# Second expert bias of an attention + mixture-of-experts block: spread in fp32 and added by VectorE out of PSUM

## The chip, the cores and the metric

The kernel runs on one core of one Trainium2 chip. The metric is the device time of one execution in microseconds (us), taken as the median of several runs. Beside it there is one profiled execution, whose span, instruction times and waits are quoted below. Engines are named as the profile does: PE is TensorE's matmuls, PEld its weight loads, DVE is VectorE, ACT is ScalarE, POOL is GpSimd, SP is SyncE; a name with a q (DVEq) is that engine's sequencer, which handles register loads, register arithmetic, waits and branches.

## What is computed

The block takes x of shape [16, 256, 128] in fp32 (4096 tokens of 128 numbers). It makes six modulation vectors from a small input c, runs a linear-attention layer on the normalised tokens, adds it to x, normalises again and runs a mixture of 8 experts on every token, of which only the best one counts:

```python
h = _layernorm(x, axis=-1) * (1 + cb) + sb
x_flat = h.reshape(-1, D)
router_probs = softmax(x_flat @ gate_w)
expert_idx, expert_w = argmax(router_probs), max(router_probs)
for e in range(8):
    h = gelu(x_flat @ w1[e] + b1[e])          # 128 -> 512
    y = h @ w2[e] + b2[e]                      # 512 -> 128
    out = out + where(expert_idx == e, expert_w, 0)[:, None] * y
x = x + gb * out
```

The second expert bias is b2, of shape [8, 128] in fp32. It is the only part of the computation that the change concerns.

## The kernel before, in words

The work has two stages that overlap. In the first stage the 16 batches of 256 tokens pass through a software pipeline of nine steps, one batch entering per turn; the turns are numbered 0 to 23. Turns 8 to 15 are a hardware loop, the others are unrolled. The last step of a batch writes its tokens as rows into a table in HBM, sorted by expert, each row with the normalised token, its gate vector, its residual x, its weight and its number.

The second stage works on 39 tiles of 128 rows, each of one expert only. SP fetches a tile from the table into one of 12 buffers `got`. PE transposes it (L1059), multiplies it with the expert's first matrix in four chunks (L1073, function `up`), ACT applies gelu with the bias b1 (L565, `hidden`), PE multiplies the result with the second matrix (L1085, `down`), DVE scales the product and adds the residual (`tile`), and POOL scatters the 128 rows to the output (L478, `scatter`). Tiles 0 and 1 are finished within turns 22 and 23, tiles 2 to 11 in unrolled code after the turns, tiles 12 to 35 in a hardware loop of two laps of 12, and tiles 36 to 38 in unrolled code again. While tiles 2 to 5 are finished, DVE also works out the plan of the later tiles (`plan_late`), on which SP waits before it fetches tile 10.

Nothing plans the order of the work: it is written out by hand for each engine, and semaphores hold the engines together. Three parts of it matter here.

**DVE.** For each tile j it first runs `weights(j + 3)`: it waits until PE has finished `up(j)`, reads the expert number of tile j + 3 out of SBUF into a register (`value_load`, L965), and copies that expert's first matrix into one of three buffers (L966). Then `tile(j)` runs: it waits for PE's product (`y_ready`) and for the scatter of three tiles before (`stored`), writes the row numbers (`dst_no`, L974), scales the product by weight and gate out of PSUM (`scaled`, L976), waits for that, and adds the residual (`res`, L979). `weights` ends with tile 35's turn, so tiles 36 to 38 have no such copy.

**PE.** For each step it transposes tile j + 1, runs `up(j)` and then `down(j - 1)`. `up` waits for the copied matrix (`w1_done`), `down` for the gelu (`actT_done`) and for one of two PSUM buffers `y_ps` to be free: this is when DVE has finished `scaled` two tiles before (`sum_done`). `down` ends with one more matmul (L1087) that adds the bias: a [128, 128] tile of ones in bf16 times the expert's column block of `b2_rows`.

**b2.** SP loads b2 as [8, 128] (L345). POOL clears `b2_rows`, which is [128, 1024] in bf16, and splits b2 into three bf16 parts whose sum is the fp32 value (L444 to L454, semaphore `b2_step`). SP waits for the parts and moves them into the first three rows of `b2_rows` (L356 to L359, `b2_moved`), so that the product of ones with `b2_rows` gives b2 in every row of the tile. PE waits for them once, in turn 21 (L1187).

Of the kernel before, what the change touches and what calls it, by code (L numbers as in the profile page):

```python
# [20 lines left out]
BF16 = mybir.dt.bfloat16  # L21
# [6 lines left out]
P = 128  # L28
# [17 lines left out]
PAIR = 2  # L46
# [76 lines left out]
def adaln_block(nc, x, Wq, Wk, Wv, Wu, Wo, gate_w, w1, b1, w2, b2, c, wmod, out):  # L123
# [4 lines left out]
    with ctx:  # L128
# [29 lines left out]
        w2_sb = sb("w2_sb", [P, EXPERTS * FF])  # L158
        b1_in = sb("b1_in", [EXPERTS * CH, P])
        b1T = sb("b1T", [P, EXPERTS * CH])  # L160
        b2_in = sb("b2_in", [EXPERTS, D])
        b2_rest = sb("b2_rest", [EXPERTS, 2, D])
        b2_part = sb("b2_part", [EXPERTS, 3, D], BF16)
        b2_rows = sb("b2_rows", [P, EXPERTS * D], BF16)
        c_in = sb("c_in", [BATCHES, D])
        c_tanh = sb("c_tanh", [P, BATCHES])
        c_twice = sb("c_twice", [P, BATCHES])
# [80 lines left out]
        tT = sb("tT", [P, TRI, P])  # L248
        w1_tile = sb("w1_tile", [P, TRI, FF])
        actT = sb("actT", [P, TRI, FF])  # L250
        scaled = sb("scaled", [P, PAIR, D])
        res = sb("res", [P, TRI, D])

# [25 lines left out]

        c_loaded, wmod_loaded, w_loaded = sem("c_loaded"), sem("wmod_loaded"), sem("w_loaded")  # L280
        gate_loaded, b1_loaded, b2_loaded = sem("gate_loaded"), sem("b1_loaded"), sem("b2_loaded")
        experts_loaded, b2_moved = sem("experts_loaded"), sem("b2_moved")
        x_loaded = [sem(f"x_loaded{b}") for b in X_FIRST]
        mod_stored = sem("mod_stored")
        gate_spread = [sem(f"gate_spread{g}") for g in range(GROUPS)]
        gate2_spread = [sem(f"gate2_spread{g}") for g in range(GROUPS)]

        consts = sem("consts")
        b2_step, b1T_ready, b1T_done = sem("b2_step"), sem("b1T_ready"), sem("b1T_done")
        wT_ready, wT_done = sem("wT_ready"), sem("wT_done")  # L290
        cT_ready, c_tanh_done, c_step = sem("cT_ready"), sem("c_tanh_done"), sem("c_step")
        mod_ready, mod_step, mod_done = sem("mod_ready"), sem("mod_step"), sem("mod_done")
# [23 lines left out]
        w1_first_done = sem("w1_first_done")  # L316
        tT_ready, tT_done = sem("tT_ready"), sem("tT_done")
        hid_ready, actT_done = sem("hid_ready"), sem("actT_done")
        y_ready, sum_done, res_done = sem("y_ready"), sem("sum_done"), sem("res_done")
        dst_done = sem("dst_done")  # L320
        stored = [sem(f"stored{s}") for s in range(TRI)]

# [7 lines left out]
        @block.sync  # L330
        def _(sp):
            def load_x(g):
                first, end = X_FIRST[g], (X_FIRST + (BATCHES,))[g + 1]
                sp.dma_start(x_sb[:, first:end, :, :].rearrange("p b t d -> p b (t d)"),
                             x_b[first:end].rearrange("b p t d -> p b (t d)")).then_inc(x_loaded[g], 16)

            sp.dma_start(c_in[:, :], c).then_inc(c_loaded, 16)
            sp.dma_start(wmod_sb[:, :], wmod).then_inc(wmod_loaded, 16)
            load_x(0)
            for n, w in enumerate((Wv, Wu, Wo)):  # L340
                sp.dma_start(w_in[:, 2 + n, :], w).then_inc(w_loaded, 16)
            for g in range(1, 4):
                load_x(g)
            sp.dma_start(gate_sb[:, :], gate_w).then_inc(gate_loaded, 16)
            sp.dma_start(b2_in[:, :], b2).then_inc(b2_loaded, 16)  # L345
            sp.dma_start(b1_in[:, :], b1.rearrange("e (ch f) -> (e ch) f", ch=CH)).then_inc(b1_loaded, 16)

            sp.wait_ge(mod_done, 2)
            sp.dma_start(mod_dram, mod_rows[:, :, :].rearrange("b j d -> b (j d)")).then_inc(mod_stored, 16)
            sp.wait_ge(mod_stored, 16)  # L350
            for g in range(GROUPS):
                sp.dma_start(gateB[:, g * GROUP:(g + 1) * GROUP, :],
                             mod_dram[g * GROUP:(g + 1) * GROUP, 0:D].partition_broadcast(P)).then_inc(gate_spread[g], 16)
            load_x(4)

            sp.wait_ge(b2_step, 6)  # L356
            for n in range(3):
                sp.dma_start(b2_rows[n:n + 1, :].rearrange("o (e f) -> o e f", e=EXPERTS),
                             b2_part[:, n, :]).then_inc(b2_moved, 16)  # L359

            def turn(t):
                if at(t, FETCH_TURN):
                    for s in range(RING):
                        sp.wait_ge(scattered[s], 16 * (T * len(range(s, EARLY_BATCHES, RING)) + 1))
                    sp.wait_ge(plan_done, 1)
                if t.loop is None and t.first >= FETCH_TURN:
                    for j in range((t.first - FETCH_TURN) * FETCHES, min((t.first - FETCH_TURN + 1) * FETCHES, EARLY)):
                        fetch(j, j)
                if t.live(5):
                    sp.wait_ge(x2_done, t.b(5) + 1)  # L370
                for g in range(GROUPS):
                    if at(t, GATE2_TURN + g // 2):
                        sp.dma_start(gate2B[:, g * GROUP:(g + 1) * GROUP, :],
                                     mod_dram[g * GROUP:(g + 1) * GROUP, D:2 * D].partition_broadcast(P)).then_inc(gate2_spread[g], 16)
                if t.live(6):

                    if t.loop is not None:
                        load_expert(t.b(8))
            def fetch(j, s):

                row = sp.value_load(first_i[0:1, bass.ds(j, 1)], min_val=0, max_val=EXPERTS * TOKENS - P)
                sp.dma_start(got[:, s, :].bitcast(U32), table[bass.ds(row, P), :]).then_inc(fetched[s], 16)

            def load_expert(e):

                sp.dma_start(w1_sb[:, bass.ds(e * FF, FF)], w1[bass.ds(e, 1)].rearrange("o d f -> d (o f)")).then_inc(experts_loaded, 16)
                sp.dma_start(w2_sb[:, bass.ds(e * FF, FF)].rearrange("p (ch d) -> p ch d", ch=CH),
                             w2[bass.ds(e, 1)].rearrange("o (ch f) d -> f (o ch) d", ch=CH)).then_inc(experts_loaded, 16)

            turns(sp, turn)  # L390


            for s in range(RING):
                sp.wait_ge(scattered[s], 16 * (T * (BATCHES // RING) + 1))
            sp.wait_ge(plan_done, 2)
            for j in range(EARLY, LOADS):
                fetch(j, j)
            with sp.Fori(1, TILES // LOADS) as lap:
                for s in range(LOADS):
                    sp.wait_ge(res_done, LOADS * (lap - 1) + s + 1)  # L400
                    fetch(LOADS * lap + s, s)
            for j in range(TILES // LOADS * LOADS, TILES):
                sp.wait_ge(res_done, j - LOADS + 1)
                fetch(j, j % LOADS)

        @block.gpsimd
        def _(pool):
# [25 lines left out]
            for lo, hi in ((0, EARLY), (EARLY, TILES)):  # L433
# [6 lines left out]
                           allow_small_or_imprecise_dtypes=True).then_inc(consts, 1)  # L440
            nc.gpsimd.iota(token_no[:, :, :], [[SEQ, BATCHES], [1, T]], base=0, channel_multiplier=T,
                           allow_small_or_imprecise_dtypes=True).then_inc(consts, 1)

            nc.gpsimd.memset(b2_rows[:, :], 0.0).then_inc(b2_step, 1)  # L444
            pool.wait_ge(b2_loaded, 16)
            nc.gpsimd.tensor_copy(b2_part[:, 0, :], b2_in[:, :]).then_inc(b2_step, 1)
            pool.wait_ge(b2_step, 2)
            nc.gpsimd.tensor_tensor(b2_rest[:, 0, :], b2_in[:, :], b2_part[:, 0, :], ALU.subtract).then_inc(b2_step, 1)
            pool.wait_ge(b2_step, 3)
            nc.gpsimd.tensor_copy(b2_part[:, 1, :], b2_rest[:, 0, :]).then_inc(b2_step, 1)  # L450
            pool.wait_ge(b2_step, 4)
            nc.gpsimd.tensor_tensor(b2_rest[:, 1, :], b2_rest[:, 0, :], b2_part[:, 1, :], ALU.subtract).then_inc(b2_step, 1)
            pool.wait_ge(b2_step, 5)
            nc.gpsimd.tensor_copy(b2_part[:, 2, :], b2_rest[:, 1, :]).then_inc(b2_step, 1)  # L454


            def clear_table():

# [202 lines left out]
        def _(dve):  # L661
# [306 lines left out]
            def tile(j, k, s, lap):  # L968

                got_j = got[:, k, :]  # L970
                dve.wait_ge(y_ready, j + 1)
                if not (isinstance(j, int) and j < TRI):
                    dve.wait_ge(stored[s], 16 * lap)
                nc.vector.tensor_tensor(dst_no[:, s:s + 1], got_j[:, ROW_TOK:ROW_TOK + 1], skip[:, bass.ds(j, 1)],  # L974
                                        ALU.add).then_inc(dst_done, 1)
                nc.vector.scalar_tensor_tensor(out=scaled[:, k % PAIR, :], in0=y_ps[:, k % PAIR, :], scalar=got_j[:, ROW_W:ROW_W + 1],  # L976
                                               in1=got_j[:, ROW_G:ROW_G + D], op0=ALU.mult, op1=ALU.mult).then_inc(sum_done, 1)
                dve.wait_ge(sum_done, j + 1)
                nc.vector.tensor_tensor(res[:, s, :], scaled[:, k % PAIR, :], got_j[:, ROW_X:ROW_X + D], ALU.add).then_inc(res_done, 1)  # L979
# [50 lines left out]
        def _(pe):  # L1030
# [46 lines left out]
            def down(j, k, s):  # L1077

                e = expert_of(j)
                pe.wait_ge(actT_done, j + 1)  # L1080
                if not (isinstance(j, int) and j < PAIR):
                    pe.wait_ge(sum_done, j - PAIR + 1)
                y = y_ps[:, k % PAIR, :]
                for ch in range(CH):
                    nc.tensor.matmul(y, actT[:, s, ch * P:(ch + 1) * P], w2_sb[:, bass.ds(e * FF + ch * D, D)], start=(ch == 0), stop=False)  # L1085

                nc.tensor.matmul(y, ones[:, :], b2_rows[:, bass.ds(e * D, D)], start=False, stop=True).then_inc(y_ready, 1)  # L1087

            def turn(t):
                if t.live(2):  # L1090
# [92 lines left out]
                for j in range(DRAIN_TILES):  # L1183
                    if at(t, TILE_TURN + j):
                        transpose_rows(j + 1, j + 1, (j + 1) % TRI, 0)
                        if j == 1:
                            pe.wait_ge(b2_moved, 48)  # L1187
                            pe.wait_ge(experts_loaded, 16 * 2 * EXPERTS)
                        if j == 2:
                            pe.wait_ge(x2_done, BATCHES)  # L1190
# [52 lines left out]
```

## Time and profile before

| what | us |
|---|---|
| median of 3 runs | 206.17 (205.18 to 206.32) |
| the profiled execution's own time | 206.41 |
| its span, first to last instruction | 204.7 |
| PE busy in the span | 174.6 |
| DVE busy in the span | 146.3 |

The span is the part of the execution that the profile shows; the profiled execution's own time has 1.7 us more around it. Busy time counts instructions that do arithmetic or move weights; register loads, waits and branches of a sequencer are not in it, so an engine can be held by its sequencer without showing as busy. The mean granted TensorE clock of the execution is 0.974 of full speed.

### The profile page before, as it was taken

The page shows a single profiled execution, that of the slowest core. Times are in us where ns is not written, and L with a number is a line of the kernel's source. Part 1 is how long each engine was busy: PE and PEld are TensorE (multiplying, and loading weights), DVE is VectorE, ACT ScalarE, POOL GpSimd, SP SyncE. Part 2 cuts the span into 40 slices and gives each one's busy share as a digit, 9 for nine tenths or more (in the row PEclk, how much of TensorE's full clock was granted, in tenths as well). Part 3 has the DMA queues.
Part 4 walks back from the last instruction along what each step waited for, and adds up shares of the span by engine and source line. Part 5 has one row for each costly group of instructions (what it writes and reads, how often), then busy time and mean ns, then how long its engine had stood idle before and what let it go on. Part 6 is the DMA issues. An engine that isn't in the chain of part 4 may idle for free.

```text
span 204.7 us, 6233 instructions
## 1 busy us (share of the span) xinstructions
PE 174.6 (85%) x1313; PEld 148.7 (73%) x1314; DVE 146.3 (72%) x813; ACT 141.3 (69%) x461; POOL 109.6 (54%) x172
## 2 busy tenths in 40 slices
PE   0878888899999999999676889999999999999800
PEld 0644556677777777777566679799999999999700
DVE  1785799989999999899977889665646546556310
ACT  2235756899999999998687846566676766767400
POOL 8212383337665666665874667654635445445430
PEclk9999999999999999999978999999999999999975
DMA  5618487305555455522783233277666454200000
GB/s 161 192 42 225 148 290 141 88 2 182 183 180 179 142 180 180 181 81 95 245 263 100 77 116 111 74 188 196 187 173 170 140 144 115 68 25 30 15 0 0
DMA packets 22297, 27.17 MB, mean 133 GB/s; under 512 B 2727, under 2 KB 18737, under 8 KB 22272
## 3 DMA queue, kind: packets, MB, share of 16 engines
q1 hardware_dynamic: 18240, 16.75, 30.1%
q0 software_dynamic: 3744, 10.01, 13.7%
q8 instruction: 9, 0.15, 0.3%
q14 instruction: 16, 0.13, 0.3%
q10 hardware_dynamic: 288, 0.13, 0.2%
HBM read 16.85 MB, written 10.48 MB: 134 GB/s over the span
## 4 chain that ended last, share of the span: by engine, by line
PE 41%; DVE 21%; ACT 17%; issue 9%; DMA 4%; POOL 2%; DVEq 1%; SPq 1%; ACTq 0%; POOLq 0%
PE ps L1073 14%; PE ps L1085 13%; ACT xn L583 3%; PE ps L1125 3%; ACT hT L600 2%; ACT h2T L627 2%; DMA wmod_sb<-in_L_wmod_dram 2%; ACT xn L605 2%; PE ps L1059 2%; DVE err L740 2%; ACT k_sb L589 1%; PE ps L1116 1%; ACT v_sb L590 1%; DVE gated L901 1%; PE ps L1102 1%
## 5 line engine op out<-in xcount | busy, mean ns | idle before, releaser
L565 ACT ACTIVATE actT<-ps,b1T 128x128 f32<-128x128 f32 x156 | 44.7, 367 | 26.3 <-PE ps L1073 25.4
L478 POOL DMA_INDIRECT out_dram<-res,dst_no x39 | 38.7, 991 | 33.7 <-DVE res L979 23.3
L1073 PE MATMUL ps<-tT,w_tile 128*128 128x128 f32 x312 | 43.3, 281 | 0.3 <-DVE w_tile L966 0.3
L1085 PE MATMUL ps<-w_sb,actT 128*128 x312 | 41.9, 277 | 1.1 <-DVE scaled L976 0.7
L523 POOL DMA_INDIRECT row_table<-rows,row_no x32 | 32.3, 1009 | 19.7 <-POOL rows L513 9.0
L1085 PEld LDWEIGHTS ps<-w_sb,actT 128*128 128x128 f32 x312 | 37.9, 192 | 2.5 <-issue 2.4
L1073 PEld LDWEIGHTS ps<-tT,w_tile 128*128 128x128 f32 x312 | 39.3, 196 | 0.5 <-issue 0.4
L966 DVE COPY w_tile<-w_sb 128x512 f32 x36 | 15.5, 431 | 19.3 <-PE ps L1073 12.3
L488 POOL TENSOR_TENSOR gain<-silu_u,inv 128x256 f32<-128x256 f32 x16 | 10.0, 626 | 23.4 <-DVE inv L752 23.4
L583 ACT ACTIVATE xn<-x_sb,shift,inv 128x128 f32<-128x128 f32 (+1 forms) x32 | 14.0, 488 | 2.9 <-DVE shift L889 2.7
L1125 PE MATMUL ps<-wkvuT,hT 128*128 128x384 f32 x32 | 14.2, 528 | 1.5 <-ACT hT L600 1.3
L605 ACT ACTIVATE xn<-x_sb,shift,inv 128x128 f32<-128x128 f32 x32 | 14.4, 516 | 0.0
L1161 PE MATMUL ps<-wkvuT,hT 128*128 128x384 f32 x32 | 13.6, 509 | 0.0
L974 DVE TENSOR_TENSOR dst_no<-got,skip 128x1 uint32<-128x1 f32 x39 | 6.2, 160 | 10.2 <-PE ps L1087 6.0
L976 DVE SCALAR_TENSOR_TENSOR scaled<-ps,got 128x128 f32<-128x128 f32 x39 | 13.4, 343 | 0.0
L979 DVE TENSOR_TENSOR res<-scaled,got 128x128 f32<-128x128 f32 x39 | 11.6, 297 | 1.3
L1102 PE MATMUL ps<-v_sb,k_sb 128*128 128x128 f32 x64 | 11.1, 296 | 1.3 <-ACT v_sb L590 0.5
L558 ACT ACTIVATE tT<-ps 128x128 f32<-128x128 f32 x39 | 11.3, 290 | 1.2 <-PE ps L1059 1.2
L1170 PEld LDWEIGHTS ps<-ident_gate,h2T 128*128 128x128 f32 x64 | 9.6, 193 | 3.6 <-ACT h2T L627 0.7
L1102 PEld LDWEIGHTS ps<-v_sb,k_sb 128*128 128x128 f32 x64 | 8.3, 190 | 4.6 <-ACT v_sb L590 3.9
L1155 PE MATMUL ps<-kv_sb,qT 128*128 128x128 f32 x64 | 10.8, 291 | 0.8 <-DVE kv_sb L826 0.7
L1059 PE MATMUL ps<-ident_gate,got 128*128 128x128 f32 x39 | 11.0, 281 | 0.5 <-DMA got<-row_table 0.4
(184 smaller groups left out, 419.4 us busy)
## 6 DMA issues: line engine op xcount, KB each, us to landing
got<-row_table SPq DMA_DIRECT2D x39, 193.0 KB, 2.7
w_sb<-in_L_ffn_w_dram SPq DMA_DIRECT2D x16, 256.0 KB
row_table<-got POOLq DMA_DIRECT2D x4, 386.0 KB, 3.7
gateB<-mod_rows SPq DMA_DIRECT2D x4, 256.0 KB, 5.2
x_sb<-in_L_attn_x_dram SPq DMA_DIRECT2D x1, 1024.0 KB, 8.4
gate2B<-mod_rows SPq DMA_DIRECT2D x4, 256.0 KB, 5.1
out_dram<-res,dst_no POOLq DMA_INDIRECT x39
x_sb<-in_L_attn_x_dram SPq DMA_DIRECT2D x1, 512.0 KB, 4.8
```

The lines of the kernel that those rows point to most:

```text
L478: nc.gpsimd.indirect_dma_start(out=out_rows, out_offset=bass.IndirectOffsetOnAxis(ap=dst_no[:, s:s + 1], axis=0), in_=res[:, s, :], in_off ...
L523: nc.gpsimd.indirect_dma_start(out=table, out_offset=bass.IndirectOffsetOnAxis(ap=row_no[:, s, n:n + 1], axis=0), in_=rows[:, s, n, :].bit ...
L565: last = nc.scalar.activation(actT[:, s, ch * P:(ch + 1) * P], hid_ps[:, k % PAIR, ch * P:(ch + 1) * P], ACT.Gelu, bias=b1T[:, bass.ds(e * ...
L583: nc.scalar.activation(xn[:, s % PAIR, n, :], x_sb[:, bass.ds(b, 1), n, :].rearrange("p o d -> p (o d)"), ACT.Identity, scale=inv[:, ip, L ...
L605: nc.scalar.activation(xn2[:, s % PAIR, n, :], x2_sb[:, s, n, :], ACT.Identity, scale=inv[:, ip, LN2_LO + n:LN2_LO + n + 1], bias=shift[:, ...
L966: nc.vector.tensor_copy(w1_tile[:, s, :], w1_sb[:, bass.ds(e * FF, FF)]).then_inc(w1_done, 1)
L1059: nc.tensor.transpose(tT_ps, got[:, k, ROW_H:ROW_H + D], ident[:, :]).then_inc(tT_ready, 1)
L1073: last = nc.tensor.matmul(hid_ps[:, k % PAIR, ch * P:(ch + 1) * P], w1_tile[:, s, ch * P:(ch + 1) * P], tT[:, s, :], start=True, stop=True)
L1085: nc.tensor.matmul(y, actT[:, s, ch * P:(ch + 1) * P], w2_sb[:, bass.ds(e * FF + ch * D, D)], start=(ch == 0), stop=False)
L1102: last = nc.tensor.matmul(kv_ps, k_sb[:, s % PAIR, n, :], v_sb[:, s % PAIR, n, :], start=(n == 0), stop=(n == T - 1))
L1125: nc.tensor.matmul(kvu_ps[:, 0, :], hT[:, s % PAIR, 0:P], wkvuT[:, :], start=True, stop=True)
L1161: nc.tensor.matmul(kvu_ps[:, 1, :], hT[:, s % PAIR, P:2 * P], wkvuT[:, :], start=True, stop=True).then_inc(kvu_ready, 1)
```

## The change

b2 is no longer split into bf16 parts. `b2_rows` becomes an fp32 tile [128, 1024], filled by one DMA that reads b2 once for each of the 128 partitions (512 KB in all). SP issues that DMA at the beginning of turn 16, before it waits for that turn's batch; the small load, POOL's six instructions, SP's wait for them and the three moves are gone. PE's matmul with ones and its wait for `b2_moved` are gone, so the last of the four L1085 matmuls signals `y_ready`. `tile(j)` on DVE reads the tile's expert number into a register, waits for the product, and adds the expert's block of `b2_rows` to it out of PSUM into a new SBUF tile `y_sb`; `scaled` reads `y_sb` and waits for it (`y_done`). PE's wait for a free PSUM buffer is now for `y_done` instead of `sum_done`.

```diff
-        b2_in = sb("b2_in", [EXPERTS, D])
-        b2_rest = sb("b2_rest", [EXPERTS, 2, D])
-        b2_part = sb("b2_part", [EXPERTS, 3, D], BF16)
-        b2_rows = sb("b2_rows", [P, EXPERTS * D], BF16)
+        b2_rows = sb("b2_rows", [P, EXPERTS * D])
...
+        y_sb = sb("y_sb", [P, PAIR, D])
...
-            sp.dma_start(b2_in[:, :], b2).then_inc(b2_loaded, 16)
...
-            sp.wait_ge(b2_step, 6)
-            for n in range(3):
-                sp.dma_start(b2_rows[n:n + 1, :].rearrange("o (e f) -> o e f", e=EXPERTS),
-                             b2_part[:, n, :]).then_inc(b2_moved, 16)
-
             def turn(t):
+                if at(t, 2 * STEPS):
+                    sp.dma_start(b2_rows[:, :].rearrange("p (e d) -> p e d", e=EXPERTS), b2.partition_broadcast(P)).then_inc(b2_loaded, 16)
...
-            nc.gpsimd.memset(b2_rows[:, :], 0.0).then_inc(b2_step, 1)
-            pool.wait_ge(b2_loaded, 16)
-            nc.gpsimd.tensor_copy(b2_part[:, 0, :], b2_in[:, :]).then_inc(b2_step, 1)
...
             def tile(j, k, s, lap):
 
                 got_j = got[:, k, :]
+                e = dve.value_load(expert_i[0:1, bass.ds(j, 1)], min_val=0, max_val=EXPERTS - 1)
                 dve.wait_ge(y_ready, j + 1)
+                if isinstance(j, int) and j == 0:
+                    dve.wait_ge(b2_loaded, 16)
+                nc.vector.tensor_tensor(y_sb[:, k % PAIR, :], y_ps[:, k % PAIR, :], b2_rows[:, bass.ds(e * D, D)], ALU.add).then_inc(y_done, 1)
                 if not (isinstance(j, int) and j < TRI):
                     dve.wait_ge(stored[s], 16 * lap)
                 nc.vector.tensor_tensor(dst_no[:, s:s + 1], got_j[:, ROW_TOK:ROW_TOK + 1], skip[:, bass.ds(j, 1)],
                                         ALU.add).then_inc(dst_done, 1)
-                nc.vector.scalar_tensor_tensor(out=scaled[:, k % PAIR, :], in0=y_ps[:, k % PAIR, :], scalar=got_j[:, ROW_W:ROW_W + 1],
+                dve.wait_ge(y_done, j + 1)
+                nc.vector.scalar_tensor_tensor(out=scaled[:, k % PAIR, :], in0=y_sb[:, k % PAIR, :], scalar=got_j[:, ROW_W:ROW_W + 1],
                                                in1=got_j[:, ROW_G:ROW_G + D], op0=ALU.mult, op1=ALU.mult).then_inc(sum_done, 1)
...
                 if not (isinstance(j, int) and j < PAIR):
-                    pe.wait_ge(sum_done, j - PAIR + 1)
+                    pe.wait_ge(y_done, j - PAIR + 1)
                 y = y_ps[:, k % PAIR, :]
                 for ch in range(CH):
-                    nc.tensor.matmul(y, actT[:, s, ch * P:(ch + 1) * P], w2_sb[:, bass.ds(e * FF + ch * D, D)], start=(ch == 0), stop=False)
-
-                nc.tensor.matmul(y, ones[:, :], b2_rows[:, bass.ds(e * D, D)], start=False, stop=True).then_inc(y_ready, 1)
+                    last = nc.tensor.matmul(y, actT[:, s, ch * P:(ch + 1) * P], w2_sb[:, bass.ds(e * FF + ch * D, D)], start=(ch == 0), stop=(ch == CH - 1))
+                last.then_inc(y_ready, 1)
...
-                            pe.wait_ge(b2_moved, 48)
```

## Rows read from the trace of the kernel before

**Rows 1.** The page, part 1: busy us (share of the span) xinstructions.

```profile
PE 174.6 (85%) x1313; PEld 148.7 (73%) x1314; DVE 146.3 (72%) x813; ACT 141.3 (69%) x461; POOL 109.6 (54%) x172
```

**Rows 2.** Chain that ended last, loop of tiles: start us, us, what.

```profile
184.69 0.06 PE ps L1087
184.74 0.12 PE ps L1059
184.86 0.89 PE ps L1073 x8
185.75 0.89 PE ps L1085 x8
```

**Rows 3.** DVE in the loop, timeline: start us, us, engine, line, what [idle <-releaser].

```profile
174.62 0.43 DVE L966 COPY w_tile<-w_sb 128x512 f32 x1 [0.55 <-PE ps L1073]
175.07 0.16 DVE L974 TENSOR_TENSOR dst_no<-got,skip 128x1 uint32<-128x1 f32 x1
175.15 0.34 DVE L976 SCALAR_TENSOR_TENSOR scaled<-ps,got 128x128 f32<-128x128 f32 x1
175.53 0.29 DVE L979 TENSOR_TENSOR res<-scaled,got 128x128 f32<-128x128 f32 x1
176.37 0.43 DVE L966 COPY w_tile<-w_sb 128x512 f32 x1 [0.55 <-PE ps L1073]
```

**Rows 4.** SP's queue, timeline: start us, us, what.

```profile
15.67 4.09 SPq L358 DMA_DIRECT2D b_rows<-b_part  x3
27.76 7.37 SPq L373 DMA_DIRECT2D gate2B<-mod_rows  x4
...
82.97 0.38 SPq L387 DMA_DIRECT2D w_sb<-in_L_ffn_w_dram  x1
94.91 5.36 SPq L382 DMA_DIRECT2D got<-row_table  x5
```

**Rows 5.** The page, part 6: DMA issues, KB each, median us to landing.

```profile
gate2B<-mod_rows SPq DMA_DIRECT2D x4, 256.0 KB, 5.1
```

**Rows 6.** POOL at the start, timeline.

```profile
16.58 1.27 POOL L467 TENSOR_TENSOR wo_gate<-woT,gateB 128x512 f32<-128x512 f32 x1 [5.29 <-DMA gateB<-mod_rows]
```

**Rows 7.** Line L965, 173 to 176 us: duration ns min/median/max, first and last start.

```profile
L965 DVEq FUSED_REGOPS  x4: 57/124/190, 173.8 to 176.0; - x4
L965 DVEq TENSOR_LOAD <-expert_i x2: 301/308/314, 173.9 to 175.6; - x2
```

**Rows 8.** Groups of instructions, line L826: busy us, mean ns of one.

```profile
L826 DVE TENSOR_TENSOR kv_sb<-ps,head_mask 128x128 f32<-128x128 f32 x16 | 4.5, 281 | 0.0
```

**Rows 9.** DVE in the unrolled tiles 0 to 11, timeline.

```profile
116.52 0.15 DVE L974 TENSOR_TENSOR dst_no<-got,skip 128x1 uint32<-128x1 f32 x1
...
128.72 0.16 DVE L974 TENSOR_TENSOR dst_no<-got,skip 128x1 uint32<-128x1 f32 x1 [0.87 <-DMA out_dram<-res,dst_no]
...
135.74 0.43 DVE L966 COPY w_tile<-w_sb 128x512 f32 x1 [0.45 <-issue]
...
136.53 0.29 DVE L979 TENSOR_TENSOR res<-scaled,got 128x128 f32<-128x128 f32 x1
137.27 0.43 DVE L966 COPY w_tile<-w_sb 128x512 f32 x1 [0.45 <-issue]
...
142.10 0.29 DVE L979 TENSOR_TENSOR res<-scaled,got 128x128 f32<-128x128 f32 x1
```

**Rows 10.** DVE at the end of the loop and of the tiles, timeline.

```profile
189.25 0.29 DVE L979 TENSOR_TENSOR res<-scaled,got 128x128 f32<-128x128 f32 x1
...
194.68 0.29 DVE L979 TENSOR_TENSOR res<-scaled,got 128x128 f32<-128x128 f32 x1
```

**Rows 11.** Windows: stretch, us, busy us (x) of PE, PEld, DVE, ACT, POOL, clock, DMA, GB/s.

```profile
10.00:20.00 10.00, 7.97 (x29) 4.75 (x28) 6.79 (x37) 4.37 (x13) 2.36 (x5) 1.00 0.47 119
...
100.00:105.00 5.00, 3.18 (x21) 2.08 (x20) 4.83 (x34) 4.60 (x12) 4.20 (x7) 1.00 0.83 246
105.00:109.00 4.00, 3.96 (x24) 3.89 (x24) 2.63 (x20) 2.92 (x8) 1.83 (x4) 0.57 0.75 231
```

More of the change, by code:

```diff
@@ L281, in adaln_block @@
         gate_loaded, b1_loaded, b2_loaded = sem("gate_loaded"), sem("b1_loaded"), sem("b2_loaded")
-        experts_loaded, b2_moved = sem("experts_loaded"), sem("b2_moved")
+        experts_loaded = sem("experts_loaded")
         x_loaded = [sem(f"x_loaded{b}") for b in X_FIRST]
@@ L288, in adaln_block @@
         consts = sem("consts")
-        b2_step, b1T_ready, b1T_done = sem("b2_step"), sem("b1T_ready"), sem("b1T_done")
+        b1T_ready, b1T_done = sem("b1T_ready"), sem("b1T_done")
         wT_ready, wT_done = sem("wT_ready"), sem("wT_done")
@@ L318, in adaln_block @@
         hid_ready, actT_done = sem("hid_ready"), sem("actT_done")
-        y_ready, sum_done, res_done = sem("y_ready"), sem("sum_done"), sem("res_done")
+        y_ready, y_done, sum_done, res_done = sem("y_ready"), sem("y_done"), sem("sum_done"), sem("res_done")
         dst_done = sem("dst_done")
@@ L442, in _ @@
                            allow_small_or_imprecise_dtypes=True).then_inc(consts, 1)
-            nc.gpsimd.memset(b2_rows[:, :], 0.0).then_inc(b2_step, 1)
-            pool.wait_ge(b2_loaded, 16)
-            nc.gpsimd.tensor_copy(b2_part[:, 0, :], b2_in[:, :]).then_inc(b2_step, 1)
[L447 to L454, printed above, removed]
             def clear_table():
```

## The prediction

> **What bounds the kernel now.** I read the busy times first. PE has the most, 85%, and DVE has 72% [rows 1]; that alone does not say who sets the pace of the tiles. The chain of work that ended last does: in the loop it is nothing but PE. One tile is 0.06 us of the matmul with ones, 0.12 of transpose, 0.89 of `up` and 0.89 of `down`, 1.96 us in all [rows 2]. So the edit takes 0.06 us per tile off the engine that sets the pace.
>
> Then I looked at how much room DVE has inside 1.96 us, in its timeline [rows 3]. The four instructions of a tile are busy for about 1.2 us. But there is a second kind of gap: between the start of `res` at 175.53 and the next copy of a matrix at 176.37 lie 0.84 us, of which `res` fills 0.29 and 0.55 is idle, put down to PE. PE had long finished that product, so it is not PE. It is the register load of the expert number: on DVE's sequencer the load at 175.6 follows right behind the start of `res`, takes 0.31 us, and register arithmetic of up to 0.19 us at a time follows it before the copy can go [rows 7]. The reader should see that a load costs about 0.84 us from the instruction ahead of it to the instruction that needs it, and that busy time shows none of it. The change adds a second such load to every tile.
>
> **The parts that cost nothing.** At the start POOL loses six instructions and SP a 4 KB load and three moves. POOL then waits 5.29 us for `gateB` before its next instruction [rows 6], so its six instructions were covered. SP's moves end at 19.76, and its next issue is at 27.76 [rows 4]. If those covers were gone, at most the moves' 4.09 us would be won. PE's dropped wait was for these same moves, and stands in turn 21, behind the expert loads and the first fetches.
>
> The new DMA of 512 KB goes behind the last expert load, which SP has issued by 83.35; SP's next issue is at 94.91 [rows 4]. Four issues of 256 KB took 7.37 us together, waits included, and each landed after 5.1 us [rows 4, 5]. Twice the size bounds the new one between one such issue (1.8 us) and two (3.7 us), and its landing between 5.1 and 10.2 us: it is over by 97.3 at the latest, and the first reader, tile 0's step, is at 116.52 [rows 9]. If the 11.6 us of cover were gone, the first fetch would come up to 3.7 us later. I take 0 for all of this. `dst_no` and the wait for `stored` move behind the sum; they lie beside it, since `scaled` needs the sum anyway.
>
> **PE.** It loses 0.06 us per tile, 39 times 0.06 = 2.3 us if PE stays the bound. It waits for `y_done`, which comes before `scaled` instead of behind it.
>
> **DVE, per tile in the loop.** I walk the path of one tile with nothing to wait for from outside.
> - From the start of `res` to the copy: 0.84, as now [rows 3].
> - From the copy to the sum: the same steps, a register load, arithmetic and a wait folded into it. The load can start when the copy is handed over, so the copy's 0.43 lies beside it, as `res` lies beside the load now. I take 0.84 again. Lower bound 0.74, as in the unrolled tiles, where j is a constant (136.53 to 137.27 [rows 9]); upper bound 0.94, one more register step of 0.1.
> - From the sum to `scaled`: the sum reads PSUM and SBUF at 128x128 in fp32, as the product in L826 does, 0.281 us [rows 8]; `scaled`, which also reads PSUM, takes 0.34 [rows 3]. These are the bounds; L826 is the nearer, being the same operation type with two tensors. A dependent instruction starts 0.03 to 0.04 behind its source (175.49 to 175.53 [rows 3]). Together 0.31.
> - From `scaled` to `res`: 0.38 as now [rows 3]. Reading SBUF in place of PSUM may change 0.34; the bounds are 0.29, which is `res`, and 0.34 [rows 3], and since the scalar operand stays I take 0.34.
>
> The sum is 0.84 + 0.84 + 0.31 + 0.38 = 2.37 us, with bounds 2.22 and 2.53. PE's new need is 1.90. **DVE becomes the bound**, and PE waits for `w1_done` and `y_done`, being at most two tiles ahead. What stands behind DVE's new wait for `y_done` are `scaled`, `res` and the next load; POOL's scatter waits for `res`.
>
> On the size of `scaled` the Trainium skill, Perfetto Trace Analysis, "Optimizing Scalar/DVE Operations", gives an access overhead on DVE of about 60 ns for SBUF and 125 ns for PSUM. By that `scaled` would lose 65 ns, an estimate from that page, and the loop's 24 tiles 1.6 us. The rows do not bear it out: L826 with an operand in PSUM takes 0.281 [rows 8], and `res` with both in SBUF takes 0.29 [rows 3].
>
> **The sum over the tiles.**
> - Tiles 0 to 11, unrolled. From the copy to `res` a tile now takes 0.79 (135.74 to 136.53 [rows 9]); it will take 0.74 + 0.31 + 0.38 = 1.43, so 0.64 more. DVE runs without waiting through tiles 0 to 8 (its idle time between them is the load), but for tile 4, where it stands 0.87 us until an earlier scatter has landed [rows 9]; the later arrival absorbs that. Tiles 0 to 4: 5 x 0.64 - 0.87 = 2.3. This also delays the plan, and with it tile 10's fetch, by 2.3 us, but DVE itself is later still by then. Tiles 5 to 8: 4 x 0.64 = 2.6. Tiles 9 to 11 took 142.10 - 136.53 = 5.57 [rows 9], at PE's pace; a full unrolled tile will be 0.74 + 1.43 = 2.17, three 6.5, so 0.9 more. Together 5.8.
> - The loop, 24 tiles: now 189.25 - 142.10 = 47.15 [rows 9, 10]; then 24 x 2.37 = 56.9. That is 9.7 more.
> - Tiles 36 to 38 have no copy: 1.43 each, 4.3, against 194.68 - 189.25 = 5.4 now [rows 10]; PE has by then its last product ready in time. That is 1.1 less.
>
> The total is 5.8 + 9.7 - 1.1 = 14.4 us. Behind `res` of tile 38 all stays. On the profiled execution's 206.41 that gives 220.8; the median shown is 0.24 lower, so I forecast **220.6**.
>
> **Rivals.** *The load is hidden, and the kernel gets faster.* If DVE's sequencer ran on while `scaled` and `res` wait for their sources, the load for the next copy would be over when `res` starts. Only the load behind the copy would be left in a tile, and the path would be 0.84 + 0.31 + 0.38 and some 0.2 until the copy, about 1.7 us, under PE's 1.90. The place is the register load in front of each copy; it decides where DVE's path falls below 1.90. Then the loop wins 24 x 0.06 = 1.4 us, the early tiles lose about 0.2, and the time is 205.0. Against it: `res` itself has waited for `scaled` until 175.49, and the load is not seen until 175.6, behind the start of `res`; the idle 0.55 repeats in both tiles shown [rows 3, 7]. The rule that would make it so is in the Trainium skill, Perfetto Trace Analysis, "DVE / Act Engine Instruction": once an instruction is pushed into the wait queue, the sequencer is ready for the next one. By that rule the load would stand before 175.53, and the trace does not agree. I give it 0.07.
>
> *The clock falls.* A PE that waits part of each tile may lose its clock: the stretch from 105 to 109 ran at 0.57, behind one in which PE was busy 3.18 of 5 us [rows 11]. At the lower level, 1.2 GHz, a tile needs 2 x 1.90 = 3.8 us, and the loop alone 24 x 1.4 = 34 us more, about 255 in all. Against it: PE will be busy 1.90 of each 2.37 us, and the stretch from 10 to 20 with 7.97 of 10 us ran at 1.00 [rows 11]. I give it 0.03.
>
> *Both pull level.* Part of the added path hides (the load overlaps more than I see, and the loop ends at some 1.95 to 2.0 per tile). Time 205.5 to 207. For it speaks only that no row shows this load behind this copy; 0.03.
>
> **The numbers.** The forecast has 0.87. A difference of 0.5%, about 1 us, is what a measurement of this kernel can tell from none. Within the forecast, 2.22 per tile takes 24 x 0.15 = 3.6 off in the loop and 0.4 in the unrolled tiles, so 216.5; 2.53 adds 3.8 and about 0.7, and if tile 4's wait is not absorbed 0.9, so 226. The range is 216.5 to 226; the rivals, 0.13, are left out. Faster is the first rival, 0.07; the same the third, 0.03; slower the rest, 0.90.
>
> **What would show it.** Right: in the chain that ended last the loop is DVE's `res`, register load, copy, register load, sum, `scaled`, with hardly any PE; the copy-to-sum distance is near 0.84 with about 0.4 idle behind the copy; `res` to `res` is near 2.37; PE has about 0.5 us idle per tile, ended by DVE; the clock stays at 1.00. The sum's own time near 0.28 and `scaled` near 0.34 check the two sizes. Wrong: the period of the loop at 1.90 with PE in the chain, a load that starts before `res`, or a granted clock below 1 between 140 and 200.

## The result, and the profile after

| | before | after |
|---|---|---|
| median, us | 205.94 (205.18 to 206.32, 4 runs) | 223.78 (223.00 to 223.89, 4 runs) |
| span of the profiled execution, us | 204.7 | 222.1 |
| mean granted clock | 0.974 | 0.964 |

After takes 1.0863 times as long, interval 1.0821 to 1.0905: 17.8 us more in the median; the span of the profiled execution grew by 17.4. The forecast was 220.6, and its range, 216.5 to 226.0, holds the result.

The page of after, part 1 (busy us, share of the span, instructions), beside [rows 1]:

```profile
PE 182.7 (82%) x1274; PEld 150.8 (68%) x1275; DVE 158.2 (71%) x852; ACT 141.7 (64%) x461; POOL 106.8 (48%) x166
```

DVE is busy 12 us longer, about what 39 sums of 0.29 us account for (11.4), and its share of the span has even fallen, from 72 to 71%. PE still shows the most. Going by this line alone one would look for the bound on PE. The chain of waits says otherwise. Here it is for one tile of the loop, in after (start us, us, what), beside [rows 2]:

```profile
184.09 0.07 DVE res L965
184.20 0.31 DVEq L946
184.55 0.19 DVEq L946
...
184.93 0.08 DVE w_tile L947
185.04 0.30 DVEq L952
185.38 0.19 DVEq L952
...
185.78 0.08 DVE y_sb L956
...
185.99 0.15 DVE dst_no L959
186.14 0.33 DVE scaled L962
186.50 0.07 DVE res L965
```

PE does not appear in it. "DVEq" is DVE's own sequencer: L946 is the register load ahead of the copy, L952 the new one ahead of the sum, and each shows twice, 0.31 us for the load and 0.19 us for the longest of its register steps. Of the 2.41 us from `res` to `res`, 1.0 us are these four pieces, and the copy, which is 0.43 us long, appears with 0.08 only, because the second load starts 0.11 us behind the copy's start, and the load with its steps outlasts the copy.

DVE's timeline of after (start us, us, engine, line, what, idle before and its releaser) shows the same tile, beside [rows 3], with places from the early tiles, the loop and the last tile, beside [rows 9, 10]:

```profile
125.37 0.29 DVE L956 TENSOR_TENSOR y_sb<-ps,b_rows 128x128 f32<-128x128 f32 x1 [0.83 <-issue]
...
157.27 0.29 DVE L965 TENSOR_TENSOR res<-scaled,got 128x128 f32<-128x128 f32 x1
158.35 0.43 DVE L947 COPY w_tile<-w_sb 128x512 f32 x1 [0.80 <-issue]
...
178.68 0.29 DVE L965 TENSOR_TENSOR res<-scaled,got 128x128 f32<-128x128 f32 x1
180.03 0.43 DVE L947 COPY w_tile<-w_sb 128x512 f32 x1 [1.05 <-issue]
...
184.09 0.29 DVE L965 TENSOR_TENSOR res<-scaled,got 128x128 f32<-128x128 f32 x1
184.93 0.43 DVE L947 COPY w_tile<-w_sb 128x512 f32 x1 [0.55 <-issue]
185.78 0.29 DVE L956 TENSOR_TENSOR y_sb<-ps,b_rows 128x128 f32<-128x128 f32 x1 [0.42 <-issue]
185.99 0.15 DVE L959 TENSOR_TENSOR dst_no<-got,skip 128x1 uint32<-128x1 f32 x1
186.11 0.35 DVE L962 SCALAR_TENSOR_TENSOR scaled<-y_sb,got 128x128 f32<-128x128 f32 x1
186.50 0.29 DVE L965 TENSOR_TENSOR res<-scaled,got 128x128 f32<-128x128 f32 x1
187.33 0.43 DVE L947 COPY w_tile<-w_sb 128x512 f32 x1 [0.55 <-issue]
...
212.18 0.29 DVE L965 TENSOR_TENSOR res<-scaled,got 128x128 f32<-128x128 f32 x1
```

In the loop, from 184.09 on, the four steps of the forecast can be read off as distances between starts: `res` to copy 0.84, copy to sum 0.85 here (0.76 in two tiles of three), sum to `scaled` 0.33, `scaled` to `res` 0.39. That makes 2.31 us for most tiles. Over the whole loop, from `res` of tile 11 at 149.77 to that of tile 35 at 207.44, it is 57.67 / 24 = 2.40, since some tiles take longer in the sequencer: behind 157.27 the copy comes after 1.08 us (the load alone took 556 ns there, against 306 as a rule), and behind 178.68, where the lap branches, after 1.35.

The sequencer's records for one load in after, L946 (duration ns min/median/max, first and last start), beside [rows 7]:

```profile
L946 DVEq FUSED_REGOPS  x2: 57/124/190, 184.1 to 184.5; - x2
L946 DVEq TENSOR_LOAD <-expert_i x1: 313/313/313, 184.2 to 184.2; - x1
L946 DVEq SEQ_ASSERT  x1: 23/23/23, 184.8 to 184.8; - x1
```

The price is not the load alone. Behind its 0.31 us stand a register step of 190 ns and an assertion that the number lies between 0 and 7, with some 35 to 45 ns between the pieces. None of this counts as busy. The groups of after (busy us, mean ns of one, then idle time before them and what ended it) show it as idle time:

```profile
L1059 PE MATMUL ps<-tT,w_tile 128*128 128x128 f32 x312 | 45.4, 287 | 6.9 <-DVE w_tile L947 4.7
...
L947 DVE COPY w_tile<-w_sb 128x512 f32 x36 | 15.5, 430 | 19.6 <-issue 10.5
L956 DVE TENSOR_TENSOR y_sb<-ps,b_rows 128x128 f32<-128x128 f32 x39 | 11.4, 292 | 15.8 <-issue 12.0
...
L962 DVE SCALAR_TENSOR_TENSOR scaled<-y_sb,got 128x128 f32<-128x128 f32 x39 | 14.0, 359 | 0.0
```

The sum takes 292 ns and nothing in its own time is surprising. What counts is the idle time ahead of it, 15.8 us, of which 12.0 ended by "issue", that is, by DVE's own sequencer. PE now waits 4.7 us for DVE's copy at L1059, where before it waited 0.3. PE's idle time in the loop is 57.67 - 53.56 = 4.1 us, or 0.17 per tile, less than the half microsecond that the prediction named as a sign: the eight matmuls of a step now spread over 0.98 us instead of 0.89, and a wait shows only beyond the modelled end of the matmul ahead of it. The starts show it better: between two tiles' first matmuls at L1059 lie 2.40 us (185.51 and 187.91). The window over the loop, beside [rows 11] (stretch, us, busy us of PE, PEld, DVE, ACT and POOL, clock, DMA share, GB/s):

```profile
149.77:207.44 57.67, 53.56 (x407) 47.61 (x408) 33.55 (x120) 31.68 (x119) 24.08 (x24) 1.00 0.30 86
```

The clock stayed at 1.00, the upper of its two levels. PE shows 53.56 us busy of 57.67 for the same 24 tiles that took it 47.15 before; DVE shows 58%, and sets the pace.

The start cost nothing, as forecast. SP's queue in after, beside [rows 4]:

```profile
83.46 0.36 SPq L355 DMA_DIRECT2D b_rows<-in_L_ffn_b_dram  x1
94.79 4.10 SPq L376 DMA_DIRECT2D got<-row_table  x4
```

The 512 KB DMA takes SP 0.36 us and landed after 5.6 us, and the first fetch goes out at 94.79, where it was 94.91. POOL's `wo_gate` starts at 16.43, where it was 16.58 [rows 6]. The first copy of a tile in turn 22 starts at 116.07, where it was 116.11, so everything that is late is late behind that point.

### The profile page after: what moved, and what is told of

Same layout as the page of the kernel before. It is cut to its first block, busy times and chain, and to the rows that moved or that the text cites. A ratio compares the mean times of both kernels' runs of the same rounds, so it can differ in the third digit from the quotient of the medians.

```text
span 222.1 us, 6280 instructions
## 1 busy us (share of the span) xinstructions
PE 182.7 (82%) x1274; PEld 150.8 (68%) x1275; DVE 158.2 (71%) x852; ACT 141.7 (64%) x461; POOL 106.8 (48%) x166
## 4 chain that ended last, share of the span: by engine, by line
DVE 36%; ACT 15%; issue 15%; DVEq 14%; PE 12%; DMA 2%; POOL 1%; SPq 0%; ACTq 0%; POOLq 0%
DVEq L946 7%; DVE scaled L962 6%; DVE w_tile L947 5%; DVEq L952 5%; DVE y_sb L956 3%; ACT xn L564 3%; DVE res L965 2%; DVE dst_no L959 2%; PE ps L1110 2%; ACT h2T L608 2%; ACT hT L581 2%; ACT xn L586 2%; DMA wmod_sb<-in_L_wmod_dram 2%; DVE err L721 2%; ACT k_sb L570 1%
## 5 line engine op out<-in xcount | busy, mean ns | idle before, releaser
L1059 PE MATMUL ps<-tT,w_tile 128*128 128x128 f32 x312 | 45.4, 287 | 6.9 <-DVE w_tile L947 4.7
L1059 PEld LDWEIGHTS ps<-tT,w_tile 128*128 128x128 f32 x312 | 39.0, 195 | 13.4 <-issue 8.6
L1071 PE MATMUL ps<-w_sb,actT 128*128 x312 | 45.1, 288 | 0.6 <-ACT actT L546 0.5
L1071 PEld LDWEIGHTS ps<-w_sb,actT 128*128 128x128 f32 x312 | 38.6, 194 | 2.6 <-issue 1.4
L947 DVE COPY w_tile<-w_sb 128x512 f32 x36 | 15.5, 430 | 19.6 <-issue 10.5
L956 DVE TENSOR_TENSOR y_sb<-ps,b_rows 128x128 f32<-128x128 f32 x39 | 11.4, 292 | 15.8 <-issue 12.0
L962 DVE SCALAR_TENSOR_TENSOR scaled<-y_sb,got 128x128 f32<-128x128 f32 x39 | 14.0, 359 | 0.0
L965 DVE TENSOR_TENSOR res<-scaled,got 128x128 f32<-128x128 f32 x39 | 11.5, 294 | 1.3
L1087 PE MATMUL ps<-v_sb,k_sb 128*128 128x128 f32 x64 | 11.1, 296 | 1.6 <-ACT v_sb L571 0.7
```

Source lines behind the costliest of these rows:

```text
L947: nc.vector.tensor_copy(w1_tile[:, s, :], w1_sb[:, bass.ds(e * FF, FF)]).then_inc(w1_done, 1)
L956: nc.vector.tensor_tensor(y_sb[:, k % PAIR, :], y_ps[:, k % PAIR, :], b2_rows[:, bass.ds(e * D, D)], ALU.add).then_inc(y_done, 1)
L1059: last = nc.tensor.matmul(hid_ps[:, k % PAIR, ch * P:(ch + 1) * P], w1_tile[:, s, ch * P:(ch + 1) * P], tT[:, s, :], start=True, stop=True)
L1071: last = nc.tensor.matmul(y, actT[:, s, ch * P:(ch + 1) * P], w2_sb[:, bass.ds(e * FF + ch * D, D)], start=(ch == 0), stop=(ch == CH - 1))
L1087: last = nc.tensor.matmul(kv_ps, k_sb[:, s % PAIR, n, :], v_sb[:, s % PAIR, n, :], start=(n == 0), stop=(n == T - 1))
```

## Where the 17.4 us are

`res` of a tile in after, less `res` of the same tile in before, is how late DVE is by then:

| tile | before | after | late by | forecast |
|---|---|---|---|---|
| 0 | 116.97 | 118.05 | 1.1 | 0.6 |
| 4 | 129.17 | 132.63 | 3.5 | 2.3 |
| 8 | 136.53 | 142.75 | 6.2 | 4.9 |
| 11 | 142.10 | 149.77 | 7.7 | 5.8 |
| 35 | 189.25 | 207.44 | 18.2 | 15.5 |
| 38 | 194.68 | 212.18 | 17.5 | 14.4 |

The loop adds 10.5 us (forecast 9.7), the tail gives back 0.7 (forecast 1.1), and the largest miss, 1.9 us, lies in tiles 0 to 11.

## The experiments

The theory is that of the prediction: the register load that the third step needs sits in DVE's instruction stream, cannot be hidden there, and lifts DVE's path over PE's 1.90; the sum itself would fit. The rivals are that the sum and its place in the chain cost the time, that DVE's later arrival costs it through other engines, or that something at the start does. The load-only run, the run without the load, the version with kept registers and the one that loads a tile ahead shared one chip with before at 206.33 (205.15 to 207.56); the other four shared another with before at 206.03 (204.94 to 207.41). Ratios are to the before of the same chip; tile times are from one profiled execution of each.

**The load alone, bias still on PE.** The kernel before, with the register load put into `tile` and its value not used:

```diff
 got_j = got[:, k, :]
+e = dve.value_load(expert_i[0:1, bass.ds(j, 1)], min_val=0, max_val=EXPERTS - 1)
 dve.wait_ge(y_ready, j + 1)
```

> The kernel before with the second register load alone: tile(j) reads the expert number into a register ahead of its wait for PE, and nothing uses it; the bias stays on PE. Theory (the register load on DVE's sequencer is the larger part of the cost): a tile's path on DVE becomes 0.84 (res to copy) + 0.76 (copy to dst_no, behind the load) + 0.08 + 0.38 = 2.06 us, over PE's 1.96, so the loop gains 24 x 0.1 = 2.4 us, and each early tile some 0.4, about 3 together: 210 to 213 against 205.9. Rival A (the third step itself, the sum and its wait, is the cost): 206. Rival B (the sequencer runs ahead and hides the load): 206.

Measured: 213.59, 1.0337 times before (1.0319 to 1.0356). DVE's timeline in the loop:

```profile
177.01 0.29 DVE L980 TENSOR_TENSOR res<-scaled,got 128x128 f32<-128x128 f32 x1
177.85 0.43 DVE L966 COPY w_tile<-w_sb 128x512 f32 x1 [0.55 <-PE ps L1074]
178.75 0.16 DVE L975 TENSOR_TENSOR dst_no<-got,skip 128x1 uint32<-128x1 f32 x1 [0.47 <-PE ps L1088]
...
179.20 0.29 DVE L980 TENSOR_TENSOR res<-scaled,got 128x128 f32<-128x128 f32 x1
```

`res` to copy is 0.84, as before the edit; copy to `dst_no` is now 0.90, where it was 0.45 in [rows 3]; the period is 2.19 here and 2.11 to 2.13 in most tiles. The idle 0.47 is put down to PE's L1088, but that matmul started at 178.21 with 0.22 us to run, while DVE's sequencer was busy with the load and its steps until 178.55. A load whose value nobody uses costs 7.3 us in the median. In the profiled execution it is 8.0: 2.9 by tile 11, 6.2 in the loop, and 1.1 given back in the tail. That is above the range expected: copy to `dst_no` took 0.82 in most tiles where 0.76 was expected, and the loop's mean was 2.224.

**The third step without the load.** The kernel after, where the sum reads the columns of expert 0 for every tile:

```diff
-nc.vector.tensor_tensor(y_sb[...], y_ps[...], b2_rows[:, bass.ds(e * D, D)], ALU.add)
+nc.vector.tensor_tensor(y_sb[...], y_ps[...], b2_rows[:, 0:D], ALU.add)
```

with the load above it taken out.

> The changed kernel without the second register load: the sum takes expert 0's block of b2 for every tile, so the choice of the bias row is left out; the three steps, the wait for the sum and the missing matmul with ones stay. Theory (load): the path is 0.84 + 0.34 (copy to sum) + 0.33 + 0.39 = 1.90 us, level with PE's 1.90; early tiles cost some 0.27 more each, the loop 0.06 less: 205 to 208 against 223.8. Rival A (the third step is the cost): 217 to 224, as most of the loss stays.

Measured: 206.72, 1.0022 (0.9987 to 1.0056), no difference that can be told. Its DVE timeline:

```profile
172.38 0.28 DVE L955 TENSOR_TENSOR y_sb<-ps,b_rows 128x128 f32<-128x128 f32 x1
...
172.70 0.35 DVE L961 SCALAR_TENSOR_TENSOR scaled<-y_sb,got 128x128 f32<-128x128 f32 x1
173.09 0.29 DVE L964 TENSOR_TENSOR res<-scaled,got 128x128 f32<-128x128 f32 x1
173.92 0.43 DVE L947 COPY w_tile<-w_sb 128x512 f32 x1 [0.54 <-PE ps L1058]
174.26 0.28 DVE L955 TENSOR_TENSOR y_sb<-ps,b_rows 128x128 f32<-128x128 f32 x1
```

The sum follows its copy after 0.34, that is, it overlaps the copy's end. The path is 0.84 + 0.34 + 0.32 + 0.39 = 1.89, which is PE's own 1.90, and a tile takes 1.88 in most places.

The two runs explain each other. Where the loop of before caught up after a stall, DVE went from `res` to `res` in 1.64 to 1.65, so it had some 0.3 us to spare. Here is such a place in before:

```profile
160.44 0.29 DVE L979 TENSOR_TENSOR res<-scaled,got 128x128 f32<-128x128 f32 x1
...
162.08 0.29 DVE L979 TENSOR_TENSOR res<-scaled,got 128x128 f32<-128x128 f32 x1
...
163.72 0.29 DVE L979 TENSOR_TENSOR res<-scaled,got 128x128 f32<-128x128 f32 x1
```

The third step adds 0.24 (1.88), the load alone 0.48 (2.12), both 0.67 (2.31). On DVE's path they nearly add up (0.72 against 0.67); in the time they don't, 0.4 and 7.3 us against 17.8, because the first 0.3 us of either is free.

**Both loads, without the range check.** The kernel after, where each of the two loads fills a register without the assertion (in the kernel a helper that both call, written out here):

```diff
-e = dve.value_load(expert_i[0:1, bass.ds(j, 1)], min_val=0, max_val=EXPERTS - 1)
+r = dve.alloc_register()
+dve.reg_load(r, expert_i[0:1, bass.ds(j, 1)])
+e = dve.snap(r, min_val=0, max_val=EXPERTS - 1)
+dve.free_register(r)
```

> The changed kernel with both register loads of a tile, but without the range check behind each (the program's value_load adds a test that the number lies in 0 to 7). Theory (a load's price is half the load and half the test behind it): res to copy 0.57 as the kept version shows, copy to sum about 0.5, sum to scaled 0.33, scaled to res 0.39, 1.79 us, under PE's 1.90, so 205 to 208 although the number of loads is the change's. Rival (the load from SBUF itself is the price, the test is beside it): 2.2 us or more per tile in the loop, 216 to 224.

Measured: 207.60, 1.0069 (1.0041 to 1.0097). The sequencer's records behind the load, and then the chain of waits in the loop:

```profile
L947 DVEq FUSED_REGOPS  x3: 74/74/74, 165.3 to 169.8; - x3
L947 DVEq MOVE  x3: 36/36/36, 165.9 to 170.3; - x3
```

```profile
164.84 0.11 PE ps L1053
164.94 0.89 PE ps L1067 x8
165.84 0.89 PE ps L1079 x8
166.73 0.11 PE ps L1053
```

The load itself is unchanged at 0.31. What follows it shrinks to one step of 74 ns ahead of the copy, and ahead of the sum to one of 36 ns and the step of 57 ns that waits for PE; `res` to copy falls from 0.84 to 0.57, copy to sum from 0.76 or 0.85 to 0.55 and more. The path is 1.84 where nothing delays it (the loop's mean is 1.94), and the chain is back on PE over long stretches, transposes and products of 0.11, 0.89 and 0.89 us. The profiled execution took 206.27, and of the 17.6 us by which its span is shorter than that of after, 11.1 lie in the loop, 57.67 against 46.54. The version keeps the sum, both loads and the changed start; against before they cost 1.6 us all together.

**One load per tile, its value kept.** Six registers hold the number from `weights(j + 3)` until `tile(j + 3)`; tiles 0 to 2, for which no such call goes ahead, load their own. There is no range check either (helpers written out here):

```diff
+kept = [dve.alloc_register(f"expert{n}") for n in range(2 * TRI)]
 def weights(j, s, n):
...
-    e = dve.value_load(expert_i[0:1, bass.ds(j, 1)], min_val=0, max_val=EXPERTS - 1)
+    dve.reg_load(kept[n % 6], expert_i[0:1, bass.ds(j, 1)])
+    e = dve.snap(kept[n % 6], min_val=0, max_val=EXPERTS - 1)
 def tile(j, k, s, lap):
...
-    e = dve.value_load(expert_i[0:1, bass.ds(j, 1)], min_val=0, max_val=EXPERTS - 1)
+    e = dve.snap(kept[k % 6], min_val=0, max_val=EXPERTS - 1)
```

> The changed kernel, with the expert number that weights(j) loads kept in one of six registers until tile(j) needs it, so that each tile has one register load instead of two; all else as in the change. Theory (load): as without the load, plus a register step or two: 1.90 to 2.0 us per tile in the loop, 206 to 209. Rival A (the third step): 217 to 224.

Measured: 205.59, 0.9959 (0.9932 to 0.9986). Of the versions that leave out nothing of the computation it has the lowest median, though only 0.4% below before; what it drops is the range check. DVE's timeline:

```profile
169.11 0.29 DVE L978 TENSOR_TENSOR res<-scaled,got 128x128 f32<-128x128 f32 x1
169.68 0.43 DVE L958 COPY w_tile<-w_sb 128x512 f32 x1 [0.28 <-issue]
170.12 0.29 DVE L969 TENSOR_TENSOR y_sb<-ps,b_rows 128x128 f32<-128x128 f32 x1
...
170.45 0.35 DVE L975 SCALAR_TENSOR_TENSOR scaled<-y_sb,got 128x128 f32<-128x128 f32 x1
```

`res` to copy is 0.57. Copy to sum is 0.44 here, of which 0.1 is a wait for PE, whose product ended at 169.97; in the tile before it is 0.34. With nothing to wait for, DVE's path would be 0.57 + 0.34 + 0.32 + 0.39 = 1.62. The loop takes 1.888 per tile, and its chain is PE's.

**The same with the check back behind the one load.**

```diff
-dve.reg_load(kept[n % 6], expert_i[0:1, bass.ds(j, 1)])
+dve.reg_mov(kept[n % 6], dve.value_load(expert_i[0:1, bass.ds(j, 1)], min_val=0, max_val=EXPERTS - 1))
```

> The version with kept registers and one load per tile, with the range check put back behind that one load. Theory (load and test): res to copy 0.84 to 0.9, copy to sum 0.44, sum to scaled 0.33, scaled to res 0.39, 2.0 to 2.06 us, a little over PE's 1.90: 207 to 211. Rival (the gain of the kept version came from the missing second load alone): 205 to 207.

Measured: 209.98, 1.0190 (1.0137 to 1.0243). DVE's timeline:

```profile
168.21 0.29 DVE L978 TENSOR_TENSOR res<-scaled,got 128x128 f32<-128x128 f32 x1
169.07 0.43 DVE L958 COPY w_tile<-w_sb 128x512 f32 x1 [0.57 <-issue]
169.41 0.28 DVE L969 TENSOR_TENSOR y_sb<-ps,b_rows 128x128 f32<-128x128 f32 x1
```

`res` to copy is back at 0.86, copy to sum stays 0.34, and the path is 1.91, level with PE's 1.90. In the loop most tiles take that; the mean is 2.01. So the check once per tile, with the register move that this version needs beside it, costs some 4 us in the median against the version above. In the two profiled executions it is 6.5 us, and most of it lies ahead of the loop: `res` of tile 0 comes at 119.56 and that of tile 11 at 147.46, against 116.88 and 142.58. The loop adds 2.9, and the tail gives back 1.3. The time lies in the range expected partly by luck: the path was expected at 2.0 to 2.06 and came out at 1.91, and the loss ahead of the loop was not expected. Why the first tile loses 2.7 us was not taken apart.

**The load one tile ahead, behind the copy.** The kept version, where `weights(j)` loads the number for its next call after it has issued its copy:

```diff
 nc.vector.tensor_copy(w1_tile[:, s, :], w1_sb[:, bass.ds(e * FF, FF)]).then_inc(w1_done, 1)
+dve.reg_load(kept[(n + 1) % 6], expert_i[0:1, bass.ds(j + 1, 1)])
```

> As the version with kept registers, and from tile 11 on the one load that is left is issued a tile ahead, right behind the copy and beside it, so that no load stands between res and the next copy (but once a lap). Theory (load): res to copy about 0.3, copy to sum 0.7, sum to scaled 0.33, scaled to res 0.39, 1.72 us, under PE's 1.90; the loop runs at PE's pace without the ones, 24 x 0.06 = 1.4 us less than before, the early tiles about 1 more: 204 to 207. If the time stays over 210, something other than the loads holds DVE's path.

Measured: 206.01, 0.9980 (0.9957 to 1.0004). The copy could start as soon as 0.21 behind `res`, the loop took 1.857 per tile and its chain is PE alone; but `res` of tile 11 came at 145.01, against 142.58 in the kept version. Of these 2.4 us, 1.7 were there at tile 0 already (118.54 against 116.88), for a reason that was not taken apart; then PE stood 0.66 for the fetch of tile 10, and DVE 1.61 in that tile for an earlier scatter. PE is the bound already, so DVE's shorter path brings nothing that shows: from tile 27 on a tile takes 1.90 here too, and the mean is lower because DVE entered the loop late and caught up.

**PE's part alone.** The kernel before without the matmul with ones:

```diff
-nc.tensor.matmul(y, ones[:, :], b2_rows[:, bass.ds(e * D, D)], start=False, stop=True).then_inc(y_ready, 1)
+last.then_inc(y_ready, 1)
```

> The kernel before without the matmul with ones, so that the second bias is left out; nothing is added on DVE. Theory: PE's tile falls from 1.96 to 1.90, so the loop and the tiles at PE's pace give 30 x 0.06 = 1.7 us: 203.5 to 205 against 206.2. Rival (PE's time for that matmul was covered by something else): 206.

Measured: 203.36, 0.9897 (0.9841 to 0.9954). The loop took 45.64 against 47.15, 1.5 us less, and per tile 1.902 against 1.964. That is the 0.06 of [rows 2], and it is what moving the bias off PE can bring in the loop. The median is 2.7 us lower (2.3 stood in the prediction for all 39 tiles), since `res` of tile 11 already comes 1.2 us earlier, at 140.88.

**Is the kept version faster only because a check went?** The kernel before, with its one load unchecked (the edit is that of the run with both loads unchecked):

> The kernel before with the range check behind DVE's register load taken away and nothing else. Theory: the loop is PE's and stays at 1.96 per tile; the early tiles, where DVE sets the pace, lose 0.27 each, some 5 to 8 of them, 1.5 to 2 us, of which part comes back as waiting for the first scatters: 204.5 to 206. Rival (the kept version's small gain over the kernel before comes from PE's shorter tile): 206.

Measured: 206.02, 1.0012 (0.9980 to 1.0043). Its unrolled tiles come 1.32 apart at best, where 1.53 was best before, but the loop stays at 1.965. So the second of the two explanations held: while PE is the bound, the check is free. What the kept version gains over before is then PE's shorter tile, 1.888 against 1.964; this is read from the two traces, and the difference in the medians is small.

## Why the prediction was right, and where its sizes were off

**The main step** held: DVE becomes the bound, since a second register load does not hide. The chain, the load-only run and the run without the load each show it from another side. It takes the second load and the sum together to lose 17.8 us, and the load is the larger part: without it, or with the steps behind both loads shortened, the time returns to within 0.7% of before, although the sum stays.

**The four steps of a tile in the loop**: 0.84, 0.84, 0.31 and 0.38 were forecast; 0.84, 0.76 or 0.85, 0.33 and 0.39 were measured, 2.31 where 2.37 stood. The copy-to-sum distance stayed within its bounds in all tiles of the loop but one (1.11 in tile 19). The sum's 292 ns lie 11 ns over the row it was taken from [rows 8], and `scaled` lies 12 ns over its upper bound.

**The loop as a whole** was mis-sized the other way: 2.40 on average, since a tenth of a microsecond per tile goes to tiles whose sequencer takes longer. I had taken one tile for all. That the loop's sum still came within 0.8 us is partly luck: a plain tile took 0.06 less than forecast, and the mean lay 0.09 above a plain tile. Nearly all of the slow tiles stand at the same places of both laps: the first three, at the lap's branch, and the eighth. The loops of the two runs near DVE's path have slow tiles as well, behind the branch and at other places of the lap (2.12 in most tiles and 2.224 on average in the load-only run; 1.88 and 1.978 without the load, where waits for earlier scatters are a part of it). What holds the sequencer there stays open.

**Tiles 0 to 11** were the step that failed in size: 7.7 us against 5.8. I took 0.64 for each. Tile 0 lost 1.1: `dst_no` and `scaled` now ran beside POOL's copies of rows and took 0.43 and 0.54 us in place of 0.15 and 0.34; in before, of the tile's instructions, only `res`, at 0.51, ran beside them. That these copies slow them is read from the overlap and was not tested. Tile 2 lost 1.2: no copy goes ahead of it, and 0.83 us of idle time stand ahead of its sum (the line at 125.37). Half of that is the load with its steps, which DVE's sequencer ended at 124.96; why the sum started only 0.41 us behind them, although PE had finished the product at 123.46, the trace does not show. Tile 3 lost 0.8. Tile 4's stall for an earlier scatter did absorb 0.87, as forecast: the lag even fell by 0.2 there. From tile 7 on an unrolled tile took 2.22, where 2.17 was forecast, and tile 11 took 0.35 more in the sequencer. The reading that tiles 9 to 11 of before ran at PE's pace was not right either: tile 10 stood 0.59 for an earlier scatter there. The measured 5.57 us held that wait, so the sum did not suffer by it.

**The tail** gave back 0.7 and not 1.1: its last two tiles took 1.51 each, where 1.43 was forecast (0.76, 0.33 and 0.42 for 0.74, 0.31 and 0.38), and the first 1.71, with 0.2 more in the sequencer.

**The parts at nothing**, the DMA of 512 KB, SP's moves and POOL's six instructions, cost nothing that can be seen at 116.07. None of them was run alone; this is read from the trace.

**The size of `scaled`.** It took 343 ns out of PSUM and takes 352 ns in most tiles out of SBUF (359 is its mean, with the first and the last tiles). The Trainium skill, Perfetto Trace Analysis, "Optimizing Scalar/DVE Operations", puts DVE's access overhead at about 60 ns on SBUF and 125 ns on PSUM in engine-busy time, and profiled latency at about twice that, which would have made it at least 65 ns shorter, an estimate from that page. The two rows do not agree with it: the move changed nothing but 9 ns, to the longer side.

**The rivals.** That the load would hide fell to 0.84 us from `res` to copy in the loop of after. DVE's sequencer began the first step of the load 13 to 15 ns behind the start of `res` and the load itself 0.1 us behind it (184.09 and 184.20 in the chain), not while `res` waited for `scaled`. The rule in the Trainium skill, Perfetto Trace Analysis, "DVE / Act Engine Instruction", that the sequencer is ready for its next instruction once one is pushed into the wait queue, would have let the load start behind the start of `scaled`, 0.39 us earlier; this trace does not agree, in any tile from 8 on. The clock did not fall, and in the change the two paths did not pull level; they did in the run without the second load (1.88 against 1.90) and in the version with one checked load (1.91 against 1.90).

## What to carry to other kernels

Count what an engine's sequencer does between two instructions as part of that engine's path: a number read from memory into a register can cost more than the arithmetic that needs it (here 0.48 us of path against 0.24), and no busy time shows it. Before work is moved from the engine that is the bound, measure the slack of the one that is to take it as a period of starts where that engine runs without waiting (here 1.64 against 1.96), and compare it with the moved work and its addressing together. If a value is needed twice, keep it in a register (here 205.59 without the range check and 209.98 with it, against 223.78).

## What was not expected of the hardware

The range check behind a register load costs nearly as much as the load: with it `res` to copy is 0.84 to 0.86, without it 0.57, of which the load itself is 0.31. In the two loads of a tile that is 0.47 us per tile, and in the whole kernel 223.78 against 207.60. And it is free where another engine is the bound, 206.02 against 206.03.
